# Softmax attention kept transposed through its steps, with quotients spread by transfers, and layer norms by a power

## The diff under test

The results of a step stay transposed: `comb` holds channels in its rows, and the four transposes of a step are gone. To divide, the denominators' rows go by small transfers into 16 columns, VectorE takes reciprocals, GpSimd multiplies by the gate's share, and two more transfers through DRAM spread them over the rows of their heads (`shares`). The recall of the memory is computed transposed as well, with one spread of its own (`recalled`). `wo` projects `comb` directly; four output tiles stand among step 14's last key tiles, and eight in step 15; the last four follow, their denominators spread by a matmul with `sum_rows`. The first block of queries is now projected first, and each block of keys is loaded as soon as it is stored; the score blocks of a step are ordered by key blocks. Heads are taken in another order (even and odd heads of a half are a group). In layer norms that follow an attention or a mixer, GpSimd computes `(var + eps) ** -0.5` with one power operation in place of a Newton iteration, also for the last two tiles, which VectorE did.

```diff
-FEAT = 2
-LATE_FACTORS = (2, 8)
-KEYS_AT = 18
-RECALL_AT = 54
+
+SPLITS = [(0, 0)] + [(1, b) for b in range(BLOCKS)] + [(0, b) for b in range(1, BLOCKS)]
+PBUFS = BLOCKS + 1
+KEYS_AT = 8
+RECALL_AT = 48
...
-    def roots(eng, link, lo, hi, between=lambda: None):
-
-        var, r, e1, e2 = (rstd[:, i, lo:hi] for i in range(4))
-
-        def then(ins):
-            between()
-            link(ins)
-
-        then(eng.tensor_scalar(var, mv[:, lo:hi, 1], EPS, None, ALU.add))
-        then(eng.tensor_scalar(r.bitcast(U32), var.bitcast(U32), -0.5, RSQRT_BITS, ALU.mult, ALU.add))
+    def roots(link, lo, hi):
+
+        var, r, power = (rstd[:, i, lo:hi] for i in range(3))
+        link(nc.gpsimd.tensor_scalar(var, mv[:, lo:hi, 1], EPS, None, ALU.add))
+        return nc.gpsimd.tensor_tensor(r, var, power, ALU.pow)
+
+    def newton(link, lo, hi):
+
+        var, r, e1, e2 = (rstd[:, i, lo:hi] for i in (0, 1, 3, 4))
+        link(nc.vector.tensor_scalar(var, mv[:, lo:hi, 1], EPS, None, ALU.add))
+        link(nc.vector.tensor_scalar(r.bitcast(U32), var.bitcast(U32), -0.5, RSQRT_BITS, ALU.mult, ALU.add))
         for _ in range(NEWTON):
-
-            if eng is nc.vector:
-                then(eng.scalar_tensor_tensor(out=e1, in0=r, scalar=-0.5, in1=r, op0=ALU.mult, op1=ALU.mult))
-                then(eng.tensor_tensor(e2, e1, var, ALU.mult))
-                then(eng.scalar_tensor_tensor(out=r, in0=e2, scalar=1.5, in1=r, op0=ALU.add, op1=ALU.mult))
-                continue
-            then(eng.tensor_tensor(e1, r, r, ALU.mult))
-            then(eng.tensor_tensor(e2, e1, var, ALU.mult))
-            then(eng.tensor_scalar(e1, e2, -0.5, 1.5, ALU.mult, ALU.add))
-            then(eng.tensor_tensor(r, r, e1, ALU.mult))
+            link(nc.vector.scalar_tensor_tensor(out=e1, in0=r, scalar=-0.5, in1=r, op0=ALU.mult, op1=ALU.mult))
+            link(nc.vector.tensor_tensor(e2, e1, var, ALU.mult))
+            link(nc.vector.scalar_tensor_tensor(out=r, in0=e2, scalar=1.5, in1=r, op0=ALU.add, op1=ALU.mult))
...
+                for lo, hi in ((0, 8), (8, AHEAD)):
+                    e.wait_ge(s_agg, agg_base + hi)
+                    roots(link, lo, hi).then_inc(s_scale, 1)
+                e.wait_ge(s_agg, agg_base + AHEAD + 1)
+                roots(link, AHEAD, TILES).then_inc(s_scale, 1)
...
-                link(aggregates(AHEAD, TILES))
-                v.wait_ge(s_scale, 2 * turn + 2)
-                left = iter(range(8, AHEAD))
-
-                def norm_one():
-                    t = next(left, None)
-                    if t is not None:
-                        normed(t, t + 1)
-                roots(nc.vector, link, AHEAD, TILES, norm_one)
+                aggregates(AHEAD, TILES).then_inc(s_agg, 1)
+                v.wait_ge(s_scale, scale_base + 2)
+                normed(8, AHEAD)
+                v.wait_ge(s_scale, scale_base + 3)
                 normed(AHEAD, TILES)
...
-            for n in range(BLOCKS):
-                store_parts(n, s["kd"])
-            store_parts(BLOCKS, s["qd0"])
-            e.wait_ge(s["kd"], 16 * CHUNKS * BLOCKS)
-            e.wait_ge(s["qd0"], 16 * CHUNKS)
+            store_parts(0)
             load_queries(0)
-            load_keys(0)
-            for n in range(PBUFS, SPLITS):
-                store_parts(n, s["qd"])
-
-            e.wait_ge(s["qd"], 16 * CHUNKS * (BLOCKS - 1))
+            for blk in range(BLOCKS):
+                store_parts(1 + blk)
+                if blk >= 1:
+                    e.wait_ge(s_k[0], 96 * blk)
+                load_keys(0, blk * BLOCK, (blk + 1) * BLOCK)
+            store_parts(5)
+            e.dma_start(KS[0][STACK:STACK_M].rearrange("r h n -> r (h n)"), a["ones_rows"]).then_inc(s["keyones"], 16)
+            store_parts(6)
+            store_parts(7)
+
             e.wait_ge(s["va"], TILES)
-            for ks in KS:
-                e.dma_start(ks[STACK:STACK_M].rearrange("r h n -> r (h n)"), a["ones_rows"]).then_inc(s["keyones"], 16)
             load_queries(1)
             load_queries(2)
-            e.wait_ge(s["mem"], 1)
+            e.dma_start(KS[1][STACK:STACK_M].rearrange("r h n -> r (h n)"), a["ones_rows"]).then_inc(s["keyones"], 16)
+            load_keys(1)
             e.dma_start(wo, a["Wo_T"].rearrange("(k p) e -> p k e", p=P)).then_inc(s["wo"], 16)
-            load_keys(1)
+            e.dma_start(sum_rows, a["sum_rows"]).then_inc(s["wo"], 16)
             store_max(0, 0)
+
+            e.wait_ge(s["comb"], 10)
+            for i in range(2):
+                for u in range(4):
+                    e.dma_start(cd2[:, 4 * i + u, :], rows_d[32 * u:32 * u + 8, i, :]).then_inc(s["cd"], 16)
+            e.wait_ge(s["rdo"], 1)
+            for i in range(2):
+                for u in range(4):
+                    ch, blk = u // 2, 2 * i + u % 2
+                    e.dma_start(recall_dram[8 * ch:8 * ch + 8, blk * BLOCK:(blk + 1) * BLOCK].rearrange("h (q n) -> h q n", q=16),
+                                cd2[:, 4 * i + u, :]).then_inc(s["rdst"], 16)
+            e.wait_ge(s["rdst"], 16 * 8)
+            for ch in range(CHUNKS):
+                e.dma_start(spread[:, ch, :], recall_dram[8 * ch:8 * ch + 8].rearrange("h (o n) -> h o n", o=1)
+                            .to_broadcast([8, HD, TOKENS])).then_inc(s["rdl"], 16)
+
+            def shares(st):
+
+                odd = st // BLOCKS % 2
+                e.wait_ge(s["raw"], st + 1)
+                for h in range(HPG):
+                    row = VW * h + (0 if odd else HD)
+                    e.dma_start(cden[VW * h:VW * (h + 1), :], raw[row:row + 1, :]).then_inc(s["cd"], 16)
+                e.wait_ge(s["rdo"], st + 2)
+                e.dma_start(share_dram.rearrange("h (q n) -> h q n", n=16), cden).then_inc(s["rdst"], 16)
+                e.wait_ge(s["rdst"], 16 * 8 + 16 * (st + 1))
+                for h in range(HPG):
+                    lo = VW * h + (HD if odd else 0)
+                    e.dma_start(share[odd][lo:lo + HD, :], share_dram[h:h + 1, :].to_broadcast([HD, BLOCK])).then_inc(s["rdl"], 16)
...
             for st in range(STEPS - 1):
                 store_max((st + 1) % 3, st + 1)
                 if st + 3 < STEPS:
@@ -1286,14 +1331,15 @@
                     load_queries(st + 3)
                     if st % BLOCKS == BLOCKS - 1 and st // BLOCKS + 2 < HGROUPS:
                         load_keys(st // BLOCKS + 2)
+                shares(st)
...
-            def recall(t):
-
-                if t == 0:
-                    e.wait_ge(s["qf"], 4)
+            def recall(n):
+
+                if n == 0:
                     e.wait_ge(s["memb"], 1)
-                if t >= 2:
-                    e.wait_ge(s["comb"], t - 1)
-                for ch in range(CHUNKS):
-                    ins = nc.tensor.matmul(bank[t % 2][:, ch * 8 * MW:(ch + 1) * 8 * MW], qk[0][:, ch, t * P:(t + 1) * P],
-                                           memb[:, ch], start=True, stop=True)
+                if n % 5 == 0:
+                    e.wait_ge(s["qf"], 2 + 2 * (n // 5))
+                if n >= 2:
+                    e.wait_ge(s["comb"], n - 1)
+                i, u = n // 5, n % 5
+                if u < 4:
+                    ch, blk = u // 2, 2 * i + u % 2
+                    ins = nc.tensor.matmul(bank[n % 2][:], memN[:, ch], qk[0][:, ch, blk * BLOCK:(blk + 1) * BLOCK], start=True, stop=True)
+                else:
+                    for u in range(4):
+                        ch, blk = u // 2, 2 * i + u % 2
+                        ins = nc.tensor.matmul(bank[n % 2][VW * u:VW * u + 8, :], memZ[:, ch], qk[0][:, ch, blk * BLOCK:(blk + 1) * BLOCK],
+                                               start=True, stop=True)
                 ins.then_inc(s["memo"], 1)
 
             def max_scores(b, m, j, width=VW):
 
-                h, qt, kc = j // 16, j // 4 % 4, j % 4
+                h, qt, kc = j % 16 // 4, j % 4, j // 16
                 keys = m // BLOCKS
                 if j == 0:
                     e.wait_ge(s_q[b], 96 * (m // 3 + 1))
-                    e.wait_ge(s_k[keys % 2], 96 * (keys // 2 + 1))
+                    if keys > 0:
+                        e.wait_ge(s_k[keys % 2], 96 * (keys // 2 + (BLOCKS - 1 if keys % 2 == 0 else 0) + 1))
+                if m == 0 and j % 16 == 0:
...
-            def rows_of_sums(st):
-
-                e.wait_ge(s["raw"], st + 2)
-                for q in range(4):
-                    ins = nc.tensor.transpose(bank[4][:, q * P:(q + 1) * P], raw[:, q * P:(q + 1) * P], ident[:])
-                ins.then_inc(s["rt"], 1)
+            def project(t):
+
+                if t % 4 == 0:
+                    e.wait_ge(s["wo"], 32)
+                    if t < TILES - 4:
+                        e.wait_ge(s["used"], 1 + STEPS - BLOCKS + t // 4 + 1)
+                if t == 0:
+                    e.wait_ge(s["mxd"], STEPS * 64)
+                if t >= TILES - 4:
+                    e.wait_ge(s["last"], t - TILES + 5)
```

(222 more changed lines are left out.)

210 lines of the change are left out of this document (100 added, 110 removed).

## The computation

```python
q = q * cos + rotate_half(q) * sin
k = k * cos + rotate_half(k) * sin
q, k, v = (split_heads(q), split_heads(k), split_heads(v))
k_feat = jax.nn.elu(k) + 1.0
memory = jnp.einsum('bhsd,bhse->bhde', k_feat, v)
norm_term = k_feat.sum(axis=2)
q_feat = jax.nn.elu(q) + 1.0
mem_out = jnp.einsum('bhsd,bhde->bhse', q_feat, memory)
denom = jnp.einsum('bhsd,bhd->bhs', q_feat, norm_term)[..., None]
mem_out = mem_out / denom
scores = jnp.einsum('bhqd,bhkd->bhqk', q, k) * scale
attn = jnp.einsum('bhqk,bhkd->bhqd', jax.nn.softmax(scores, axis=-1), v)
combined = g * mem_out + (1.0 - g) * attn        # g = sigmoid(gate), one for each head
combined = combined.transpose(0, 2, 1, 3).reshape(B, S, H)
return combined @ Wo.T
...
x = x + _L1_attn_ref(_layernorm(x, axis=-1), ...)   # _layernorm: (x - mean) / sqrt(var + 1e-5)
```

## The kernel as it stood

| | |
|---|---|
| time, median of 3 runs | 1402.69 us (1402.41 to 1402.97) |
| the profiled execution's own time | 1401.44 us |
| its span in the trace | 1399.6 us |
| TensorE matmul busy | 1265.8 us, 90% |
| VectorE busy | 1043.6 us, 75% |
| ScalarE busy | 704.0 us, 50% |
| GpSimd busy | 224.2 us, 16% |
| L1611 maxima, VectorE, x1024 | 645.7 us, 685 ns each |
| L1353 score blocks for the maxima, TensorE, x3856 | 374.2 us |
| L1392 scores, TensorE, x4096 | 318.3 us |
| L1416 weighted values, TensorE, x2048 | 266.2 us |

### One profiled run, no edit

One profiled execution on the slowest core, in us unless ns is written; L12 is line 12 of the kernel. 1 busy time (PEld: TensorE's weight loads), 2 busy tenths in 40 slices (PEclk: granted clock), 3 DMA queues, 4 the chain that ended last, 5 costly groups with the idle time before them and its releaser, 6 DMA issues.

```text
span 1399.6 us, 32314 instructions
## 1 busy us (share of the span) xinstructions
PE 1265.8 (90%) x13816; PEld 659.5 (47%) x13816; DVE 1043.6 (75%) x2258; ACT 704.0 (50%) x929; POOL 224.2 (16%) x340
## 2 busy tenths in 40 slices
PE   4999889979998589598999999999999999999967
PEld 3444578754447345263444434444344444443353
DVE  6555651663656668699999999999889999996074
ACT  2222011232220323635777777777677777777822
POOL 0341020015110237452000000000000000000012
PEclk9999999989999789699999999999999999999988
DMA  9589145042974002721000030000400000000011
GB/s 318 203 323 386 54 149 221 1 124 66 390 324 143 1 2 90 170 36 20 14 3 13 14 58 14 6 10 13 58 14 2 14 13 14 14 2 2 19 44 61
DMA packets 48783, 119.80 MB, mean 86 GB/s; under 512 B 12444, under 2 KB 41214, under 8 KB 44286
## 3 DMA queue, kind: packets, MB, share of 16 engines
q1 hardware_dynamic: 47108, 112.55, 24.3%
q0 software_dynamic: 1536, 5.24, 1.3%
HBM read 103.92 MB, written 13.65 MB: 84 GB/s over the span
## 4 chain that ended last, share of the span: by engine, by line
PE 77%; DVE 12%; issue 3%; ACT 3%; DMA 2%; POOL 2%; SPq 0%; DVEq 0%; ACTq 0%; POOLq 0%
PE psum L1353 16%; PE psum L1416 15%; PE psum L1392 15%; PE psum L444 5%; PE psum L559 5%; PE psum L460 3%; DVE area L1611 3%; PE psum L504 3%; PE psum L526 2%; PE psum L1025 2%; PE psum L843 2%; ACT area L1538 1%; DVE xn L206 1%; PE psum L430 1%; PE psum L265 1%
## 5 line engine op out<-in xcount | busy, mean ns | idle before, releaser
L1611 DVE TENSOR_REDUCE area<-psum 128x1 f32<-128x512 f32 x1024 | 645.7, 685 | 54.5 <-PE psum L1353 42.8
L1538 ACT ACTIVATE area<-psum 128x1024 f32<-128x1024 f32 x512 | 497.3, 1022 | 177.1 <-PE psum L1392 176.0
L1353 PE MATMUL psum<-area 96*32 96x512 bf16 (+1 forms) x3856 | 374.2, 383 | 20.9 <-DVE area L1611 8.6
L1392 PE MATMUL psum<-area 99*32 99x512 bf16 x4096 | 318.3, 381 | 2.7 <-ACT area L1538 2.7
L1416 PE MATMUL psum<-area 128*32 128x512 f32 x2048 | 266.2, 593 | 1.1 <-issue 1.1
L1353 PEld LDWEIGHTS psum<-area 96*32 96x32 bf16 (+1 forms) x3856 | 112.7, 96 | 186.5 <-issue 66.9
L1392 PEld LDWEIGHTS psum<-area 99*32 99x32 bf16 x4096 | 112.2, 97 | 166.3 <-issue 72.3
L1734 POOL TENSOR_TENSOR area<-area 128x16 f32<-128x16 f32 x16 | 3.5, 216 | 603.8 <-DVE area L1632 603.8
L254 ACT COPY xnT<-psum 128x512 f32<-128x512 f32 x48 | 27.8, 586 | 140.2 <-PE psum L265 139.7
L1416 PEld LDWEIGHTS psum<-area 128*32 128x32 f32 x2048 | 65.1, 110 | 59.1 <-issue 12.4
L444 PE MATMUL psum<-xnT,area 128*128 128x512 f32 (+1 forms) x192 | 86.0, 597 | 0.4 <-ACT area L578 0.4
(11 more groups left out here) (230 smaller groups left out, 1336.1 us busy)
## 6 DMA issues: line engine op xcount, KB each, us to landing
area<-in_expert_rows SPq DMA_DIRECT2D x32, 2176.0 KB, 10.0
area<-q_parts SPq DMA_DIRECT2D x96, 64.0 KB, 2.3
area<-k_parts SPq DMA_DIRECT2D x24, 256.0 KB, 8.7
dispatch_table<-xn SPq DMA_DIRECT2D x2, 2048.0 KB, 8.6
area<-in_L_ffn_switch_w SPq DMA_DIRECT2D x16, 256.0 KB, 4.2
k_parts<-area SPq DMA_DIRECT2D x8, 384.0 KB, 3.3
q_parts<-area SPq DMA_DIRECT2D x6, 384.0 KB, 13.1
x_res<-in_L_attn_x SPq DMA_DIRECT2D x4, 512.0 KB, 5.7
```

The source lines that it names most:

```text
L1353: ins = nc.tensor.matmul(bank[5 + (b + j) % 3][r:r + width, :], QS[b][0:STACK, h, qt * P + r:qt * P + r + width], KS[keys % 2][0:STACK, h, ...
L1392: ins = nc.tensor.matmul(bank[h][r:r + VW, :], KS[g % 2][0:STACK_M, h, kt * P + r:kt * P + r + VW], QS[b][0:STACK_M, h, :], start=True, st ...
L1538: nc.scalar.activation(PT[kt % 4][:, 2 * pair:2 * pair + 2, :], psum[:, 2 * pair * 512:(2 * pair + 2) * 512].rearrange("p (h n) -> p h n", ...
L1611: nc.vector.tensor_reduce(mx[r][:, j // 4, j % 4:j % 4 + 1], bank[5 + (r + j) % 3], AX_X, ALU.max).then_inc(s["mxd"], 1)
```

## A guess before measuring

The prediction took TensorE to be full in the attention steps (39.79 of 40 us, VectorE 37.7). Its terms, -10 -14 -2 -8 -14 +4, summed to -44 us: 1359 us likeliest, range 1343 to 1377.

## On the chip

New time over old: 1.0304, so slower.

The changed kernel takes 1444.27 us (median of 4 runs, 1442.5 to 1447.58), the kernel before 1402.55 us in the same job. The ratio is 1.0304, with a 95% interval of 1.0279 to 1.0328: slower by 3%, where 1359 us was forecast. The profiled execution has a span of 1444.0 us, 44.4 us more than before.

The account below looks back on a forecast made before the run.

Parts of the forecast that it names:

- The added row of maxima: Start of step 1: its first maxima row queues behind recall's small transfers and their waits, about +4 us once.
- Later steps' transfers fit between a third and three quarters of a step: Attention steps after the first maxima row of step 1: the small transfers fit in that part; no cost was added.
- The way to slower that the prediction gave: In-order small transfers delay GpSimd's combination, negated maxima and next step's start, 5 us in 15 steps: 1434 us; slower 0.05.
- Steps shorter by 0.7 us: Attention steps: four transposes per step go, saving 0.7 us in each of 15 steps, -10 us.
- step length of 42.2 us: Attention steps before the change: 605 matmuls in 40 us against 644 in a step, some 42.2 us.
- VectorE at 94% allows that much: Attention steps: VectorE, 94% busy, leaves room for the 0.7 us saved per step, -10 us over 15 steps.
- Keys by chunks: Before step 0: queries and first key quarter arrive early, maxima start at 566 us, not 581.85 us; -14 us.
- the reciprocal: Softmax attention: a reciprocal of 1.67 us leaves the chain of waits, -2 us.
- The end: After the last step: twelve of sixteen projections move inside, -6 us, and no wait for the last maxima, -2 us.
- the norm behind it: Layer norm after the attention: two operations replace GpSimd's Newton chain, -5 us, one of three such norms.
- 6 us come back there: Last steps: twelve projections moved inside, TensorE nearly full, return about 6 us of their 10 us.
- The norms: Three layer norms: two GpSimd operations replace the Newton chain, -5 us at each, -14 us together.

## Review

### Why the prediction was wrong

The main cause. The changed kernel is 44 us slower because small transfers that steps wait for stand behind large ones: the row of maxima of step 1 (12 KB) behind a 2 MB spread, 20.38 us from issue to landing, and twice the columns of denominators (2 KB each) behind 1.5 MB of keys, about 10 us. Together these stretches cost 45.7 us more than in the kernel before. With the spread issued during step 0 the kernel took 1422.69 us, with the key loads issued behind the small transfers 1417.85 us, with both 1395.01 us, which is 0.57% faster than the kernel before in the same job.

- **The added row of maxima, forecast at +4 us once: some +24.8 us.** The forecast counted the recall's small transfers and their waits (in the trace, scaling, eight stores and their wait are 8.9 us) and left out that the 2 MB spread behind them was issued ahead of the row. This is the largest mis-sized term. The Trainium skill, page "DMA: Bandwidth & Descriptors", section "Queues, rings and completion order", says that the transfers one engine issues are taken in ring order on each DMA engine. The trace agrees as far as it goes: the row, issued right behind the spread on the same queue, landed 20.38 us later, at 707.64 us, when GpSimd had the spread too (707.51 us), and a row issued just ahead of the spread landed in 2.25 us. That the shared queue is what held it is not shown, for with the spread on ScalarE's queue small transfers issued amid it still took 14.03 us. The same page, section "Why a DMA increments its semaphore by 16 and not by 1", lets a transfer use as many DMA engines, up to 16, as divide the outermost sizes of both its sides, which for a source of 8 rows and a target of 128 partitions gives 8 of 16, an estimate by that rule. The share of 0.47 that the trace shows between 688 and 707 us fits it; no run here tried a wider spread.

- **"Later steps' transfers fit between a third and three quarters of a step": true for 13 steps, false for the two with key loads, +20.9 us.** In the ordinary steps the transfers do fit: the intervals are 43.18 us against 43.05 us. But the transfers' place in the order of issue was not looked at for the steps in which 1.5 MB go ahead of them. VectorE waits in order, so one late column stops the maxima and with them TensorE. The way to slower that the prediction gave, a small transfer that holds up GpSimd's combination by 5 us in every step, has the right kind of cause, small transfers that come late, and the wrong place: three events, one at a row of maxima and two through VectorE's reciprocal. That it, too, would have made the kernel slower does not make it the mechanism that was seen.

- **Steps shorter by 0.7 us, -10 us in all: +1.4 us in the 11 ordinary intervals.** (The step length of 42.2 us that the forecast began with is a slip: 644 matmuls at 605 in 40 us make 42.6 us, and the intervals were 43.05 us. It does not enter the sum.) The transposes went, and TensorE came to wait for ScalarE's copy of the sums at the same place (15.9 us of weight-load waits in 15 steps). With that copy moved ahead of an exponential the wait was gone and the steps were still not shorter (560.6 against 560.4 us), since TensorE then waited as much more for VectorE's maxima. The failed step is "VectorE at 94% allows that much": the forecast looked at VectorE's busy share and not at which wait would take the place of the transposes. First it was ScalarE's copy; without that it was VectorE. How much of the latter is VectorE's own work, and how much its longer wait for the columns of denominators (10.4 us of 16.3 us), was not separated.

- **Keys by chunks, -14 us, and the reciprocal, -2 us: nothing came through, or +5.4 us where the norms' gain of 5.3 us is counted for itself.** The first maxima did start 20 us earlier, at 561.5 us in place of 581.85 us, but step 0's first scores came at 641.40 us, as before (641.34 us). The failed step is that an earlier start of the maxima would bring step 0 forward by as much. After three score blocks TensorE waited 8.49 us for VectorE, which stood at a residue that waited 4.52 us for GpSimd's third parts (the third of the three bf16 parts), and then at key features that waited 3.32 us for ScalarE:

```profile
561.50 0.82 PE L1425 MATMUL psum<-area 96*128 96x512 bf16 x3 [2.99 <-DVE area L1621]
570.81 1.21 PE L1425 MATMUL psum<-area 96*128 96x512 bf16 x2 [8.49 <-DVE area L1656]
576.55 1.21 PE L1425 MATMUL psum<-area 96*128 96x512 bf16 x2 [4.54 <-DVE area L1656]
```

  Later, key rows and recall blocks, now earlier among the score blocks, made VectorE wait for TensorE, 11.3 us in 18 waits between 582 and 640 us; between 600 and 640 us VectorE was busy for 32.19 us, against 38.05 us before. With those slots put back step 0 started 4 us earlier (1391.27 us in place of 1395.01 us, both with the large transfers moved). What holds the other 16 us was not separated.

- **The end, -8 us, and the norm behind it, -5 us: -2.8 us together.** From ScalarE's last copy of the sums to the end it is 13.5 us shorter, but the last two steps are 10.7 us longer (9.1 us by the copies, which now stand 1.6 us later); they hold twelve projections of 1.06 us. The forecast had 6 us come back there.

- **The norms.** The mechanism was right. In the norm ahead of the attention the projections start at 516.99 us in place of 522.31 us, 5.3 us earlier for the two norms up to there, where 10 us were forecast. A power of 128x6 values takes 1.35 us, where the forecast by implication had two operations cost 0.5 us together, and part of GpSimd's first chain had been hidden.

With the large transfers placed well the change is worth 7 us by the profiled spans (1392.5 against 1399.6 us), not 44. Of these, 3.1 us are the last steps and the end with its norm (+10.7 and -13.8 us), and 6.0 us come from the steps with key loads, which were 1.7 and 4.3 us longer than the others in the kernel before and are as long as the others with the loads behind the small transfers; the start of the attention, the first step and the ordinary steps give back 2.0 us. The terms for the keys by chunks and for the shorter steps would have failed whatever the transfers did.

### What to carry to other kernels

Where a step waits for a small transfer, list what is issued ahead of it, for the odd steps as well as for the ordinary one; a bulk load with slack belongs behind it, or so early that it is over. Another queue is no sure way out: in the one run here that had the bulk on a queue of its own, transfers issued amid it were as late as before. And where two engines are both over 90% busy and take turns, work taken off one of them may buy nothing by itself, as here: look for which wait takes the place of the one that goes.

### What the runs showed of the hardware

- A 12 KB transfer took 20.38 us when it was issued right behind 2 MB on its own queue, and 2.25 us when it was issued 1.2 us ahead of the same 2 MB on another queue. Issued into the midst of that bulk from the queue it was not on, six loads of 64 KB took 9.1 us each (median, against 2.3 us), and four transfers of 2 KB behind them 14.03 us, with the DMA engines' mean share at 0.51 between 686 and 710 us.
- The 2 MB spread, whose source has eight rows, moved at 106 GB/s with a mean share of 0.47: half of the engines' time stayed unused in a 20 us wait.
- GpSimd's power took 1.37 us on 128x6 values and 0.83 us on 128x2, some five times one of the simple operations around it (0.2 to 0.3 us); with one addition it replaced fourteen of them, 4 us in all.
- VectorE's reciprocal of 128x128 values from PSUM took 0.95 us (mean of four), against 0.25 us for 128x16 from SBUF.
- A hole in TensorE's work also costs behind it: after 20 us of waiting, with the granted clock down at 0.50 from 698 us on, the first eight score matmuls took 1.04 us, against 0.61 us for eight such at the full clock.
